# Split keys of a cross-attention: read back from DRAM in 8 transfers instead of 12, in 56 rows instead of 48

## The chip, the cores and the metric

The kernel is one program that runs on the 8 NeuronCores of a Trainium2 chip, each with its own data. Time is device microseconds (us) of the slowest core. The kernel before takes 178.96 us (median of 3 runs, 178.69 to 178.97).

## The reference, cut to what matters

The reference is a stack of two layers over `x` (2 x 128 rows x 128 features) and a context of 2 x 2048 rows. Each layer adds a cross-attention to the context, a mixing of the rows and a feed-forward part. The change touches the cross-attention of the second layer, which has 16 heads of 8 features each:

```python
q = _split_heads(query @ wq_k + wq_b, H)          # H = 16, dh = 8
k = _split_heads(key_in @ wk_k + wk_b, H)
v = _split_heads(value @ wv_k + wv_b, H)
logits = jnp.einsum('bhqd,bhkd->bhqk', q, k) / jnp.sqrt(jnp.asarray(dh, q.dtype))
neg = (1.0 - mask.astype(q.dtype)) * -1000000000.0
logits = logits + neg[:, None, :, :]
attn = jax.nn.softmax(logits, axis=-1)
attn = attn * group_prob[:, None, :, :]
out = jnp.einsum('bhqk,bhkd->bhqd', attn, v)
```

`q` is 128 x 8 for a head, `k` is 2048 x 8, so `logits` is 128 x 2048 for each of 16 heads.

## The kernel before, in words

**Sharing.** Cores 0 to 3 work on the first batch entry and cores 4 to 7 on the second. Each core computes everything for its entry up to the end and then its own 32 of 128 output columns. No core waits for another.

**The keys.** To come near f32's precision with matmuls in bf16, queries and keys are each split into three bf16 parts (0 the largest, 2 the rest). A head's logits are a sum over products of a query part and a key part. All products of a head stand under each other in the partitions and are summed by one matmul: 8 features x 6 products = 48 rows (`ROWS`), by the list `PRODUCTS` (query part, key part). The 2048 context rows are halved: half 0 stands in partitions 0 to 47 of the tile `keys` (memory `keys_space`), half 1 in partitions 64 to 111 (`TILE = 64`). In a partition stand 16 heads x 1024 context rows, 2 KB for a head.

**The way through DRAM.** Keys are computed with (head, feature) in 128 partitions and are needed with features in the partitions and heads along them. So SP (SyncE, the only queue that issues transfers here) stores each part of each half in the DRAM tensor `k_dram` (L260, six transfers), as [half, part, feature, head, context row], where one feature of one part is a row of 32 KB. It waits until all six have landed, and then reads them back (L266) in two groups: heads 0 to 3 (4096 elements a row, 8 KB) on the semaphore `keys_in0`, and heads 4 to 15 (12288 elements, 24 KB) on `keys_in1`. Within a group, for each half, `KEY_RUNS` lists three transfers: key parts 0, 1, 2 to 24 partitions, parts 0, 1 to 16 more and part 0 to 8 more. A transfer counts 16 on its semaphore when it is done.

**What follows on SP.** The same queue then issues the weights of the last stage, `wu`, `wd`, `bd` (L272 to L274) and `wg` (L279), which are used after the attention, and after the last matmul of scores the biases `bgu` (L283), which take the place of the keys.

**The queries.** POOL (GpSimd) builds 0/1 matrices `spread` at the start (L315, one instruction for each half and query part). PE (TensorE) multiplies them with the split queries (`spread_queries`, L1008), which puts each query part in the rows of its products, and ACT (ScalarE) copies the result to `queries`.

**The order on PE.** It is written out by hand. `scores(i, half)` (L1028) makes a head's logits in four matmuls; before head 0 it waits for `keys_in0`, before head 4 for `keys_in1`. Each engine runs its list in order, so what stands behind a waiting instruction waits too: scores of head 4 are asked for right after the first half of head 1's transposes (L1049). DVE (VectorE) masks and takes maxima (L723), ACT takes exponentials (L428), PE transposes them, ACT and POOL or DVE weight them (L437, L346, L735), and PE multiplies with the values (L1065). After the 16th head come self-attention and the mixture of experts.

Of the kernel before, what the change touches and what calls it, by code (L numbers as in the profile page):

```python
# [24 lines left out]
HALF = T // 2  # L25
HEADS, DH = 16, 8
PARTS = 3

PRODUCTS = ((0, 0), (0, 1), (0, 2), (1, 0), (1, 1), (2, 0))
KEY_RUNS = ((0, 3), (3, 2), (5, 1))  # L30
ROWS = len(PRODUCTS) * DH
TILE = 64
E0, I0 = 8, 64
# [85 lines left out]
def build(nc, a, out, k_dram):  # L119
    with ExitStack() as ctx:  # L120
# [3 lines left out]
        s = {name: ctx.enter_context(nc.semaphore(name)) for name in SIGNALS}  # L124
# [23 lines left out]
        keys = keys_space[:, :].bitcast(BF16).rearrange("p (h t) -> p h t", h=HEADS)  # L148
# [91 lines left out]
        @block.sync  # L240
        def _(sp):
            sp.dma_start(start[:, :], a["start"]).then_inc(s["start_in"], 16)
            sp.dma_start(first[:, :], a["first"]).then_inc(s["first_in"], 16)
            for half in range(2):
                at = slice(half * HALF, (half + 1) * HALF)
                sp.dma_start(ctx_t[:, at], a["ctx_t"][:, at]).then_inc(s[f"ctxt_in{half}"], 16)
                sp.dma_start(mask0[:, at].bitcast(I32), a["mask0"][:, at]).then_inc(s[f"mask0_in{half}"], 16)
            sp.dma_start(ctx_r, a["ctx_r"]).then_inc(s["ctxr_in"], 16)
            sp.dma_start(se[:, :, :], a["slots"]).then_inc(s["slots_in"], 16)
            sp.dma_start(second[:, :], a["second"]).then_inc(s["second_in"], 16)  # L250
            sp.dma_start(third[:, :], a["third"]).then_inc(s["third_in"], 16)
            sp.dma_start(mask1[:, :].bitcast(I32), a["mask1"]).then_inc(s["mask1_in"], 16)
            sp.dma_start(g_t[:, :, :], a["g_t"]).then_inc(s["g_in"], 16)


            for half in range(2):
                sp.wait_ge(s["k_parts"], half + 1)
                at = slice(half * HALF, (half + 1) * HALF)
                for p in range(PARTS):
                    sp.dma_start(k_dram[half, p].rearrange("d h t -> h d t"), k_parts[:, p, at]).then_inc(s["k_saved"], 16)  # L260
            sp.wait_ge(s["k_saved"], 16 * 2 * PARTS)
            for n, heads in enumerate((slice(0, FIRST_HEADS), slice(FIRST_HEADS, HEADS))):
                for tile in range(2):
                    for product, count in KEY_RUNS:
                        row = TILE * tile + DH * product
                        sp.dma_start(keys[row:row + DH * count, heads, :],  # L266
                                     k_dram[tile, 0:count, :, heads].rearrange("p d h t -> (p d) h t"))\
                          .then_inc(s[f"keys_in{n}"], 16)

            sp.wait_ge(s["s0_masked"], 4)  # L270
            sp.wait_ge(s["k_parts"], 2)
            sp.dma_start(wu, a["wu"]).then_inc(s["wu_in"], 16)  # L272
            sp.dma_start(wd, a["wd"]).then_inc(s["wd_in"], 16)
            sp.dma_start(bd, a["bd"]).then_inc(s["bd_in"], 16)  # L274

            sp.wait_ge(s["kp_psum"], 4)
            sp.wait_ge(s["vp_psum"], 4)
            sp.wait_ge(s["o0_psum"], 1)
            sp.dma_start(wg, a["wg"]).then_inc(s["wg_in"], 16)  # L279

            sp.wait_ge(s["scores_psum"], 2 * HEADS)
            for j in range(2):
                sp.dma_start(bias[j * SLOTS:(j + 1) * SLOTS], a["bgu"][j].unsqueeze(0).to_broadcast([SLOTS, PAIRS, 2, F1]))\  # L283
                  .then_inc(s["bias_in"], 16)
            sp.wait_ge(s["out_ready"], 1)
            sp.dma_start(out, y_out[:, :]).then_inc(s["out_saved"], 16)
            sp.wait_ge(s["out_saved"], 16)
# [3 lines left out]
        def _(pool):  # L291
# [19 lines left out]
            for tile in range(2):  # L311
                for r in range(PARTS):
                    at = [g for g, (q, _) in enumerate(PRODUCTS) if q == r]
                    base = TILE * tile + DH * at[0]
                    pool.tensor_scalar(spread[:, r, :, base:base + DH * len(at)].rearrange("q n (p d) -> q n p d", p=len(at)),  # L315
                                       w["select"].rearrange("q (n d) -> q n d", n=4).unsqueeze(2)
                                       .to_broadcast([128, 4, len(at), DH]), 1.0, 0.0, ALU.mult, ALU.add)\
                        .then_inc(s["spread_ready"], 1)
# [553 lines left out]
        def _(pe):  # L872
# [139 lines left out]
            def scores(i, half):  # L1012

                if half == 0:
                    if i == 0:
                        pe.wait_ge(s["keys_in0"], 16 * 2 * len(KEY_RUNS))
                    if i == FIRST_HEADS:
                        pe.wait_ge(s["keys_in1"], 16 * 2 * len(KEY_RUNS))
                    for n, heads in enumerate(QUERY_GROUPS):
                        if i == heads[0]:  # L1020
                            pe.wait_ge(s["queries_ready"], n + 1)
                if i == 0:
                    pe.wait_ge(s["v_copied"], 4)
                else:
                    pe.wait_ge(s["scores_masked"], 2 * i + half - 1)
                for tile in range(2):
                    rows = slice(TILE * tile, TILE * tile + ROWS)
                    ins = mm(ps[:, 2 * half + tile, :], queries[rows, i, :], keys[rows, i, half * 512:(half + 1) * 512],  # L1028
                             start=True, stop=True)
                ins.then_inc(s["scores_psum"], 1)  # L1030
# [50 lines left out]
            spread_queries(0)  # L1081
            spread_queries(1)
            scores(0, 0)
            scores(0, 1)
            for n in range(2, 5):
                spread_queries(n)
            scores(1, 0)
            keep_busy("first exponentials", 4)
            scores(1, 1)
# [232 lines left out]
```

## Time and profile before

| | |
|---|---|
| median of 3 runs | 178.96 us |
| profiled execution: span of the slowest core (core 3), first to last instruction | 176.9 us |
| median less span | 2.1 us |
| spans of all cores | 173.6 to 176.9 us |
| PE busy | 151.2 us (85%) |
| DVE / ACT / POOL busy | 68% / 50% / 35% |
| DMA keys_space<-k_dram on the chain that ended last | 19% of the span |
| PE's wait for these keys | 8.3 us, once |

The span is the profiled execution's own time as far as the trace has it; the runs are timed without a profile and take in what lies around the span. Section 2 of the page cuts the span in 40 slices of 4.42 us, and each digit is a busy share in tenths. The chain that ended last goes back from the last instruction to what released each step. The share of a DMA on it is time from issue to landing, and not time in which an engine waited.

### The profile page before, as it was taken

The numbers are of one execution on the slowest core, as the hardware profiler recorded it, in microseconds if no ns is written. First come the engines' busy times: TensorE is split into PE (matmuls) and PEld (weight loads), VectorE is DVE, ScalarE is ACT, GpSimd is POOL, SyncE is SP. The second block draws the span as 40 slices with busy tenths as digits, with TensorE's granted clock in tenths as the row PEclk, the third lists the DMA queues.
The fourth block names the chain that finished last, engine by engine and source line by source line (L and its number), as shares of the span: only waits on it lengthen the run. The fifth ranks groups of instructions, "written<-read, shape, count | busy, mean of one in ns | idle before, by whom it ended". The sixth has DMA issues, their size and how long they took to land.

```text
span 176.9 us, 3013 instructions; the slowest of 8 cores (173.6 to 176.9 us)
## 1 busy us (share of the span) xinstructions
PE 151.2 (85%) x1142; PEld 105.0 (59%) x1142; DVE 120.0 (68%) x267; ACT 88.1 (50%) x146; POOL 61.8 (35%) x65
## 2 busy tenths in 40 slices
PE   7799893679679994069999999999999986999994
PEld 7653782567567782046566565656667865545564
DVE  1348799486777459008989898998953435698761
ACT  2420991117303677026888888868951210574330
POOL 5200036150463017217667655576667101000000
PEclk9999999579975569557999999999999999699996
DMA  4999997749998989897200000000498000000000
GB/s 66 308 276 372 330 335 224 228 82 150 143 98 113 107 94 118 90 394 317 126 0 4 2 0 4 0 0 6 115 196 167 0 0 4 0 0 0 6 2 4
DMA packets 3823, 19.81 MB, mean 112 GB/s; under 512 B 672, under 2 KB 928, under 8 KB 2848
## 3 DMA queue, kind: packets, MB, share of 16 engines
q1 hardware_dynamic: 3808, 19.61, 49.1%
q8 instruction: 9, 0.15, 0.4%
q14 instruction: 6, 0.05, 0.1%
HBM read 18.02 MB, written 1.59 MB: 111 GB/s over the span
## 4 chain that ended last, share of the span: by engine, by line
PE 53%; DMA 28%; issue 6%; DVE 5%; SPq 4%; POOL 2%; ACT 1%; POOLq 0%; DVEq 0%
DMA keys_space<-k_dram 19%; PE ps L1049 18%; PE ps L1065 10%; DMA early<-in_mask 6%; PE ps L1028 5%; PE ps L1182 4%; SPq L266 3%; DMA k_dram<-saved 2%; PE ps L932 2%; PE ps L1075 2%; PE ps L1164 2%; PE ps L1209 2%; PE ps L1202 2%; PE ps L1191 2%; PE ps L1159 1%
## 5 line engine op out<-in xcount | busy, mean ns | idle before, releaser
L346 POOL TENSOR_TENSOR weighted<-pc,g_t 128x512 f32<-128x512 f32 x31 | 39.6, 1282 | 37.5 <-ACT pc L437 36.8
L1049 PE MATMUL ps<-start,lg 128*128 128x128 f32 x256 | 37.4, 293 | 0.0
L1049 PEld LDWEIGHTS ps<-start,lg 128*128 128x128 f32 x256 | 29.7, 149 | 8.4 <-issue 7.3
L428 ACT ACTIVATE lg<-lg,cols 128x2048 f32<-128x2048 f32 x16 | 32.0, 1998 | 3.5 <-DVE cols L723 3.5
L735 DVE TENSOR_TENSOR weighted<-ps,g_t 128x512 f32<-128x512 f32 x33 | 22.5, 690 | 7.5 <-PE ps L1049 6.3
L437 ACT ACTIVATE pc<-ps 128x512 f32<-128x512 f32 x31 | 18.3, 592 | 17.7 <-PE ps L1049 17.6
L723 DVE CUSTOM_DVE_ANT_1 lg<-ps,mask 128x1024 f32<-128x1024 f32 x16 | 19.5, 1217 | 10.7 <-PE ps L1049 8.1
L723 DVE CUSTOM_DVE_ANT_1 lg<-ps,mask,cols 128x1024 f32<-128x1024 f32 x16 | 20.4, 1276 | 1.6 <-PE ps L1028 1.3
L883 PE MATMUL ps<-ones 128*128 128x128 f32 x120 | 20.5, 331 | 1.0 <-POOL ones L304 1.0
L1028 PE MATMUL ps<-keys_space,queries 48*128 48x512 bf16 x64 | 13.6, 428 | 8.3 <-DMA keys_space<-k_dram 8.3
L883 PEld LDWEIGHTS ps<-ones 128*128 128x128 f32 x120 | 18.8, 240 | 2.3 <-issue 1.4
L1065 PE MATMUL ps<-weighted,v 128*32 128x256 f32 x256 | 19.7, 391 | 0.0
L1028 PEld LDWEIGHTS ps<-keys_space,queries 48*128 48x128 bf16 x64 | 3.0, 94 | 19.5 <-issue 10.2
L302 POOL TENSOR_TENSOR rstd<-ve,minus_half 128x1 f32<-128x1 f32 x6 | 3.3, 544 | 25.8 <-DVE ve L534 25.8
L322 POOL TENSOR_TENSOR saved<-early,saved 128x1024 bf16<-128x1024 f32 x2 | 4.2, 2122 | 17.4 <-ACT saved L386 17.4
L878 PE MATMUL ps<-start,xn 128*128 128x128 f32 x6 | 2.3, 378 | 8.7 <-DVE xn L538 8.7
L1065 PEld LDWEIGHTS ps<-weighted,v 128*32 128x32 f32 x256 | 5.5, 109 | 4.8 <-issue 4.0
L538 DVE TENSOR_SCALAR xn<-x,mv,rstd 128x128 f32<-128x128 f32 x5 | 7.2, 1440 | 1.5 <-POOL rstd L302 1.3
L423 ACT ACTIVATE queries<-ps 128x512 bf16<-128x512 f32 (+2 forms) x5 | 2.6, 510 | 10.5 <-PE ps L1008 10.5
L373 ACT ACTIVATE lg<-lg,cols 128x512 f32<-128x512 f32 x4 | 3.2, 804 | 7.3 <-DVE cols L592 7.3
L878 PEld LDWEIGHTS ps<-start,xn 128*128 128x128 f32 x6 | 0.9, 154 | 9.8 <-DVE xn L538 9.8
L501 ACT ACTIVATE weighted<-ps 128x256 f32<-128x256 f32 x8 | 3.1, 382 | 5.9 <-PE ps L1191 5.9
(230 smaller groups left out, 237.3 us busy)
## 6 DMA issues: line engine op xcount, KB each, us to landing
early<-in_wu SPq DMA_DIRECT2D x1, 2048.0 KB, 38.4
context<-in_wg SPq DMA_DIRECT2D x1, 2048.0 KB, 43.9
keys_space<-in_bgu SPq DMA_DIRECT2D x2, 1024.0 KB, 10.4
k_dram<-saved SPq DMA_DIRECT2D x6, 256.0 KB, 3.9
keys_space<-k_dram SPq DMA_DIRECT2D x2, 576.0 KB
context<-in_ctx_t SPq DMA_DIRECT2D x2, 512.0 KB, 8.0
early<-in_mask SPq DMA_DIRECT2D x2, 512.0 KB, 9.3
context<-in_ctx_r SPq DMA_DIRECT2D x1, 1024.0 KB, 12.6
```

The source lines that it names most:

```text
L266: sp.dma_start(keys[row:row + DH * count, heads, :], k_dram[tile, 0:count, :, heads].rearrange("p d h t -> (p d) h t"))\
L346: pool.tensor_tensor(weights[i // 2 % 2][:, 4 * q:4 * q + 4, i % 2, :], pc[:, n % COPIES, :].rearrange("p (c n) -> p c n", c=4), g_t[:, 4 ...
L428: act.activation(ring[i % 3], ring[i % 3], ACT.Exp, bias=mn[:, 2 * (i % 3) + 1:2 * (i % 3) + 2], scale=-1.0, accum_out=den1[:, i:i + 1]).t ...
L437: act.activation(pc[:, n % COPIES, :], ps[:, QUARTER_BANKS[i][q], :], ACT.Copy).then_inc(s["pt_copied"], 1)
L538: dve.tensor_scalar(xn[:, :], xin, mv[:, 0:1], rstd[:, :], ALU.subtract, ALU.mult).then_inc(s["xn_ready"], 1)
L723: dve.tensor_tensor_reduce(ring[i % 3].rearrange(quarters, r=2, f=2)[:, half], ps[:, 2 * half:2 * half + 2, :], mask1.rearrange(quarters, ...
L735: dve.tensor_tensor(weights[i // 2 % 2][:, 4 * q:4 * q + 4, i % 2, :], ps[:, QUARTER_BANKS[i][q], :].rearrange("p (c n) -> p c n", c=4), g ...
L883: mm(ps[:, bank, 0:128], ones[:, :], ones[:, :], start=True, stop=True)
L1028: ins = mm(ps[:, 2 * half + tile, :], queries[rows, i, :], keys[rows, i, half * 512:(half + 1) * 512], start=True, stop=True)
L1049: ins = tp(ps[:, bank, n * 128:(n + 1) * 128], ring[i % 3][:, c * 128:(c + 1) * 128], ident)
L1065: ins = mm(ps[32 * j:32 * j + 32, VALUE_BANKS[g], 0:256], v[:, c, 32 * (i // 4):32 * (i // 4) + 32], weights[g % 2][:, c, :, :].rearrange( ...
L1182: ins = mm(ps[64 * j:64 * j + 64, bank + p % 2, 0:F1], slots_t[:, 2 * p + j, :], weight[:, 2 * p + j, :], start=True, stop=True)
```

## The change

Key parts are paired with query parts in seven products, and not six: the pair (2, 1) is new, and (0, 2) moves to the front. So the rows of a half are: key part 2, and then three times key parts 0 and 1. Key parts 0 and 1 of a half lie behind each other in `k_dram` (16 rows of 32 KB), and one transfer reads them three times, by a source with a leading dimension of 3 copies and stride 0, into 48 partitions. A second transfer brings key part 2 to 8 partitions. A half has 56 rows: partitions 0 to 55, and 64 to 119.

```diff
-PRODUCTS = ((0, 0), (0, 1), (0, 2), (1, 0), (1, 1), (2, 0))
-KEY_RUNS = ((0, 3), (3, 2), (5, 1))
+PRODUCTS = ((0, 2), (0, 0), (0, 1), (1, 0), (1, 1), (2, 0), (2, 1))
+KEY_COPIES = 3
 ROWS = len(PRODUCTS) * DH
...
                 for tile in range(2):
-                    for product, count in KEY_RUNS:
-                        row = TILE * tile + DH * product
-                        sp.dma_start(keys[row:row + DH * count, heads, :],
-                                     k_dram[tile, 0:count, :, heads].rearrange("p d h t -> (p d) h t"))\
-                          .then_inc(s[f"keys_in{n}"], 16)
+                    row = TILE * tile
+                    sp.dma_start(keys[row + DH:row + ROWS, heads, :],
+                                 k_dram[tile, 0:2, :, heads].rearrange("p d h t -> (p d) h t").unsqueeze(0)
+                                 .to_broadcast([KEY_COPIES, 2 * DH, heads.stop - heads.start, HALF]))\
+                      .then_inc(s[f"keys_in{n}"], 16)
+                    sp.dma_start(keys[row:row + DH, heads, :], k_dram[tile, 2, :, heads]).then_inc(s[f"keys_in{n}"], 16)
...
                     if i == 0:
-                        pe.wait_ge(s["keys_in0"], 16 * 2 * len(KEY_RUNS))
+                        pe.wait_ge(s["keys_in0"], 16 * 4)
                     if i == FIRST_HEADS:
-                        pe.wait_ge(s["keys_in1"], 16 * 2 * len(KEY_RUNS))
+                        pe.wait_ge(s["keys_in1"], 16 * 4)
```

On SP's queue, from the second half of heads 0 to 3 to the first transfer of weights, this stands in the kernel before. A row is line, operation, destination<-source and the destination's shape; `keys_space` is the keys' memory, `early` the place of `wu`.

```order
L266 DMA keys_space<-k_dram 24x4096
L266 DMA keys_space<-k_dram 16x4096
L266 DMA keys_space<-k_dram 8x4096
L266 DMA keys_space<-k_dram 24x12288
L266 DMA keys_space<-k_dram 16x12288
L266 DMA keys_space<-k_dram 8x12288
L266 DMA keys_space<-k_dram 24x12288
L266 DMA keys_space<-k_dram 16x12288
L266 DMA keys_space<-k_dram 8x12288
L272 DMA early<-in_wu 128x4096
```

In the changed kernel the same place on SP, from the first transfer of keys on:

```order
L265 DMA keys_space<-k_dram 48x1x4096
L269 DMA keys_space<-k_dram 8x4096
L265 DMA keys_space<-k_dram 48x1x4096
L269 DMA keys_space<-k_dram 8x4096
L265 DMA keys_space<-k_dram 48x1x12288
L269 DMA keys_space<-k_dram 8x12288
L265 DMA keys_space<-k_dram 48x1x12288
L269 DMA keys_space<-k_dram 8x12288
L273 DMA early<-in_wu 128x4096
```

Three transfers to 24, 16 and 8 partitions became two, to 48 and 8. Nothing else changes its place on SP.

On POOL, between the first `rstd` and the first `saved`, the instructions that build `spread` differ in width (before, then after):

```order
L315 TENSOR_SCALAR spread<-first 128x4x24
L315 TENSOR_SCALAR spread<-first 128x4x16
L315 TENSOR_SCALAR spread<-first 128x4x8
L315 TENSOR_SCALAR spread<-first 128x4x24
L315 TENSOR_SCALAR spread<-first 128x4x16
L315 TENSOR_SCALAR spread<-first 128x4x8
```

```order
L316 TENSOR_SCALAR spread<-first 128x4x24
L316 TENSOR_SCALAR spread<-first 128x4x16 x2
L316 TENSOR_SCALAR spread<-first 128x4x24
L316 TENSOR_SCALAR spread<-first 128x4x16 x2
```

Two of six write 16 columns for each of four heads instead of 8. PE, DVE and ACT keep their instructions and their order; PE's scores contract 56 rows instead of 48.

## Rows read from the trace of the kernel before

**Rows 1.** The page: busy shares by engine, and slices of 4.42 us.

```profile
PE 151.2 (85%) x1142; PEld 105.0 (59%) x1142; DVE 120.0 (68%) x267; ACT 88.1 (50%) x146; POOL 61.8 (35%) x65
...
PE   7799893679679994069999999999999986999994
...
DVE  1348799486777459008989898998953435698761
ACT  2420991117303677026888888868951210574330
POOL 5200036150463017217667655576667101000000
...
DMA  4999997749998989897200000000498000000000
```

**Rows 2.** The chain that ended last, about the keys: start us, us, what.

```profile
32.86 4.21 DMA k_dram<-saved
...
37.09 0.39 SPq L266
...
42.29 34.27 DMA keys_space<-k_dram
...
76.61 0.61 PE ps L1028
```

**Rows 3.** Waits of PE from 60 to 82 us: in total, times, longest.

```profile
PE ps L1028 <- DMA keys_space<-k_dram: 8.3, 1, 8.3
```

**Rows 4.** Timeline of SP, 27.2 to 44.8 us: start us, us, engine, line, operation.

```profile
27.30 6.15 SPq L260 DMA_DIRECT2D k_dram<-saved  x6
37.09 5.64 SPq L266 DMA_DIRECT2D keys_space<-k_dram  x12
42.84 0.36 SPq L272 DMA_DIRECT2D early<-in_wu  x1
```

**Rows 5.** Timeline of PE and DVE, 44 to 82 us, the idle time before in brackets.

```profile
52.73 1.46 PE L1008 MATMUL ps<-q_split,spread 32*128 32x128 bf16 x12
...
54.12 1.04 PE L1028 MATMUL ps<-keys_space,queries 48*128 48x512 bf16 x4
...
67.96 0.39 PE L1028 MATMUL ps<-keys_space,queries 48*128 48x512 bf16 x2
...
71.06 0.07 DVE L723 DVE_READ_ACCUMULATOR2_ANT cols<- 128x1 f32 x1
...
76.61 0.61 PE L1028 MATMUL ps<-keys_space,queries 48*128 48x512 bf16 x2 [8.25 <-DMA keys_space<-k_dram]
```

**Rows 6.** The page: DMA packets by size.

```profile
DMA packets 3823, 19.81 MB, mean 112 GB/s; under 512 B 672, under 2 KB 928, under 8 KB 2848
```

**Rows 7.** The page: DMA issues, KB each, median us from issue to landing.

```profile
keys_space<-in_bgu SPq DMA_DIRECT2D x2, 1024.0 KB, 10.4
...
out<-y_out SPq DMA_DIRECT2D x1, 16.0 KB, 1.5
```

**Rows 8.** Windows: busy us of each engine (instructions), then TensorE's clock, DMA share, GB/s.

```profile
44.00:48.00 4.00, 2.94 (x24) 2.75 (x24) 2.95 (x9) 1.52 (x3) 1.55 (x2) 1.00 1.09 125
48.00:62.00 14.00, 12.18 (x82) 9.44 (x83) 9.01 (x26) 4.43 (x7) 5.27 (x3) 0.61 1.05 112
62.00:75.00 13.00, 6.34 (x39) 4.72 (x37) 7.08 (x13) 6.36 (x8) 5.02 (x4) 0.76 0.95 103
76.00:80.00 4.00, 3.39 (x14) 2.19 (x15) 0.74 (x1) 1.45 (x3) 1.03 (x1) 0.50 0.99 416
...
127.00:131.00 4.00, 4.00 (x43) 2.43 (x43) 2.55 (x4) 3.45 (x5) 2.09 (x2) 1.00 0.97 209
131.00:136.00 5.00, 5.00 (x67) 3.16 (x66) 2.74 (x5) 0.58 (x2) 4.90 (x10) 1.00 1.01 210
```

**Rows 9.** The lines L1028 and L315: duration ns min/median/max, first and last start.

```profile
L1028 PE MATMUL ps<-keys_space,queries x64: 386/387/631, 54.1 to 124.1; 48*128 48x512 bf16 x64
...
L315 POOL TENSOR_SCALAR spread<-first x6: 213/240/272, 6.5 to 7.5; 128x96 bf16<-128x96 f32 x2, 128x64 bf16<-128x64 f32 x2, 128x32 bf16<-128x32 f32 x2
```

## The prediction

> **What bounds the kernel now.** I read the page first: PE is busy 85% of the span, but its digits have a hole at 66 to 80 us (4, 0, 6), in whose middle DVE, ACT and POOL stand at 0, 0 and 2 too, while the DMA digits there are 9, 8 and 9 [rows 1]. So the end is set by PE's list, and the one place where PE is held by data is this hole. The chain of waits names what holds it: the stores of the keys land at 37.07 (32.86 + 4.21), SP issues the read-back from 37.09, the last of these transfers goes from 42.29 for 34.27 us, and the scores of head 4 start at 76.61, right behind it [rows 2]. PE's waits say how much of that is exposed: 8.3 us, once [rows 3]. Behind 76.61 the chain is PE's work. So each microsecond by which the second group of keys comes later than now moves the end by one, and at most some 8 us can be won by bringing it earlier.
>
> The first group (heads 0 to 3) is not exposed. Its first reader is the matmul at 54.12, released by the queries, which PE prepares from 52.73 on; the trace has no DMA wait there. PE then works on heads 0 to 3 to 68.35 (67.96 + 0.39), DVE to 71.13, and then everything waits [rows 5].
>
> **The change part by part.**
>
> *Issues.* Twelve issues of keys take 5.64 us on SP, 0.47 each [rows 4]. Eight take 3.8. The weights behind them are issued 1.9 us earlier; `wu` is issued at 42.84 and read only after the attention, beyond the chain's long run of PE work, so that is worth 0. The last key transfer is issued at 41 and not at 42.3, but it stands in a backlog of 34 us (42.29 to 76.56), so this is worth 0 as well. The stores ahead of it and their 4.21 us stay.
>
> *Bytes.* A partition gets 32 KB (8 in group one, 24 in group two). Before, 2 x 48 partitions get 3072 KB; now 2 x 56 get 3584 KB, 17% more.
>
> *How many DMA engines carry a transfer.* This is the term that decides. The page counts 672 packets under 512 B [rows 6]. The output, 16 KB in all [rows 7], has 128 rows of 128 B, which leaves 544, and small packets of no other transfer are there, so these are completion marks, one for each DMA engine that takes part. The 25 transfers other than the read-back have 64 or 128 partitions in SBUF: with 16 engines each that is 400. The 12 key transfers have the other 144, 36 for each three, and that is 12 + 16 + 8: 24 rows ran on 12 engines, 16 on 16, 8 on 8. So an engine takes equal shares of the outermost dimension, and the number is the largest up to 16 that divides it. The new big transfer has 48 rows outermost at its destination, but at its source the outermost dimension is 3 copies. An equal share of both sides exists for 3 engines, each with one copy of 16 rows. I take 3. No transfer of before has sides that disagree in this way, so the row does not prove it.
>
> The Trainium skill, "DMA: Bandwidth & Descriptors", section "Why a DMA increments its semaphore by 16 and not by 1", says that the number is the largest up to 16 that divides the slowest dimension of both access patterns, and its "Rules for kernel authors" warn of exactly a leading zero-stride broadcast of few copies. The trace agrees on the part it can show (the 144 marks). By this rule 3 engines carry the big transfers; by the destination alone it would be 16, which is rival 3.
>
> *What one engine then carries.* Engines 0 to 7 carried, for each half, 2 rows of the 24, 1 of the 16 and 1 of the 8: 4 rows of 32 KB, 256 KB for both halves. Now engines 0 to 2 carry 16 rows of the 48 for each half, 2 x 16 x 32 KB = 1024 KB, and one row of the 8, 64 KB: 1088 KB, or 1114 thousand bytes, 4.25 times as much. A queue is worked off in order, so group two is complete when the busiest engine is through.
>
> *At what rate.* Three rates of one engine stand in the windows [rows 8], each as GB/s by 16 engines. While the weights flow alone into 128 partitions at 76 to 80 us: 416 / 16 = 26.0. While the biases, one 16 KB source read 64 times, flow into 64 partitions, 127 to 136 us: 210 / 16 = 13.1. While the keys flow, 44 to 75 us: 103 to 125, thus 6.4 to 7.8, at a DMA share of about 1 (the engines were occupied, and slow). As a check, 256 KB (262 thousand bytes) at 6.8 GB/s is 38.5 us; the trace has 76.56 - 37.09 = 39.5. The nearest row to a source that is read several times into 48 neighbouring partitions is that of the biases: 13.1. The slow rate came with 16 engines crowding on 8 to 24 partitions; with three engines in 48 partitions two of them still meet. The ends are 26.0 and 6.8.
>
> The Trainium skill, "SBUF — State Buffer", section "Door 1: The DMA port swizzle", says that partitions 32 apart share a DMA port, and four neighbours one. By it, engine 0 (partitions 8 to 23) and engine 2 (40 to 55) walk through the same four ports in step and halve each other's rate, which is the 13.1; by partitions that did not meet it would be 26.0. The trace agrees as far as the 64-partition row is half of the 128-partition one (210 against 416).
>
> *The sum.* A fixed 1.5 us from issue to landing, as for the output [rows 7].
> Group two complete: 37.1 + 1114 / 13.1 (85.0) + 1.5 = 123.6 us, against 76.6 now. Nothing new hides it: PE, DVE, ACT and POOL are already out of work in the hole. +47.0 us.
> Group one: 2 x (16 x 8) + 16 = 272 KB on engine 0, 279 / 13.1 = 21.3, complete at 37.1 + 21.3 + 1.5 = 59.9 against 54.12. PE's first scores are 5.8 us late, but its work on heads 0 to 3 (14.2 us, and DVE's to 17.0) is then over by 77, long before 123.6: +0. The cover is the longer wait behind it; if group two did land at 76.6, these 5.8 us less the 8.3 of the hole would still be nothing. At 6.8 GB/s group one comes at 79.6, still covered by its own group two at 202.
> Weights: engines 0 to 2 carry their shares of `wu`, `wd`, `bd`, `wg` behind the keys, each 1/16 of 4736 KB, 303 thousand bytes, 11.7 us at 26: there at 136, while the attention's 100 us of PE work lie ahead of their reader. +0.
>
> *Matmuls.* 64 score matmuls contract 56 rows, not 48. Their median is 387 ns for 512 columns [rows 9]. If time grew with the rows, 64 x 387 / 6 = 4.1 us; it is set by columns as far as one instruction can tell, and no row shows a gain for fewer rows, so I take 0, ends 0 and 4.1. The copies and the spreading have the same shapes.
>
> *POOL.* L315 takes 213 to 272 ns at widths of 32 to 96 elements [rows 9]; two go from 32 to 64, under 0.12 us in all, done by 8 us and read at 52.73. 0.
>
> *TensorE's clock.* It is 0.50 (1.2 GHz) at 76 to 80 us, behind the hole [rows 8]; that is the lower of its two levels, so a longer hole can't restart PE lower. 0.
>
> The profiled execution: 176.9 + 47.0 = 223.9 us of span, and 2.1 around it (178.96 - 176.9, kept as it is) gives **226 us**.
>
> **The rivals.**
>
> 1. *Three engines at full rate.* Then 1114 / 26.0 = 42.8, group two at 81.4, +4.8: 184 us. For it: the key transfers' low rate may come from the crowd of up to 16 engines, and three don't make one. Against it: even 16 calm engines halved in 64 partitions.
> 2. *Three engines at the rate that keys have now*, 6.8: 1114 / 6.8 = 163.8, group two at 202.4, +125.8: 305 us. If what slows keys is how `k_dram` is read, this or something between is it. Against it: a pool of 112 GB/s [rows 8] would be left to three engines once the others have finished. Shared equally by 16 engines at 7, eight of them end their 303 thousand bytes of weights 43 us on, five their last 66 some 5 us later at 14, and the three have 745 left, 29 us at 26: group two at 116, +39, 218 us, which lies with my forecast.
> 3. *Sixteen engines, by the destination (the other side).* Then each of the 48-row transfers gives 3 rows to an engine and the 8-row one 1: the busiest engine carries 4 rows a half as before, 256 KB. At the old rate group two lands at 76.6: 179 us. If 48 partitions at a time are less crowded than 24 and then 16, it goes faster, until the hole of 8.3 us is gone: 171 us. The point from which this decides is the number of engines: with 16 the busiest has 4 rows a half as now, with 12 already 5.
> 4. The matmul term alone, in any case: up to +4.1.
>
> **How the numbers follow.** Three engines near half rate, or in a shared pool (215 to 240): 0.50, and I say 226. Rival 1 with what lies up to 215: 0.22. Rival 2, from 240 up: 0.16, mostly below 262. Rival 3: 0.12. The likeliest alone has 215 to 240; with the full-rate case below, and the lower part of rival 2, the range is 182 to 262, and what is left out is rival 3 and the far end of rival 2, under 2 in 10. This kernel's runs tell a difference of about 0.2% (0.4 us) from none. Faster: a good half of rival 3's share not slowed by its 17% more bytes, 0.06. Same: 0.03. Slower: 0.91.
>
> **What would show it.** Packets under 512 B: 128 + 400 + 4 x (3 + 8) = 572 if three engines carry the big transfers, 624 if sixteen. PE's wait for `keys_space` near 55 us instead of 8.3, and in front of it a first wait of some 6 us for group one. DMA share near 2 or 3 of 16 engines (0.1 to 0.2) for tens of microseconds once the weights are through. Work after head 4's scores unchanged at 100 us. I would be wrong in the step of the engines if the packets say 624, in the rate if group two lands far from 123.6, and in the matmuls if their median left 387 ns.

## The result and the profile after

| | before | after |
|---|---|---|
| median | 178.93 us (4 runs, 178.69 to 178.97) | 220.66 us (4 runs, 219.04 to 222.76) |
| ratio | 1 | 1.227, 95% interval 1.220 to 1.234 |
| span of the profiled execution | 176.9 us | 217.3 us |
| PE waits for keys | 8.3 us, once | 50.4 us, twice |
| packets under 512 B | 672 | 572 |

In some executions the cores of a die show a lower granted clock and the run is a few per cent longer; ratios leave such runs out, and so do times that name how many of the runs they rest on.

The change costs 41.7 us by the medians, and 40.4 by the spans of the two profiled executions. The forecast was 226 us.

The page of the changed kernel (busy us and share of the span; then busy tenths in slices, now of 5.43 us; last the DMA packets):

```profile
span 217.3 us, 3009 instructions; the slowest of 8 cores (213.8 to 217.3 us)
...
PE 147.8 (68%) x1142; PEld 101.0 (46%) x1142; DVE 119.7 (55%) x267; ACT 88.1 (41%) x146; POOL 61.9 (28%) x65
...
PE   7898927876006980000001999999999999699995
...
DVE  1557977557004474000000589999999644479971
...
DMA  5999965599898121112111100000000890000000
...
DMA packets 3755, 20.33 MB, mean 94 GB/s; under 512 B 572, under 2 KB 828, under 8 KB 2748
```

PE is as busy as before in microseconds (147.8, before 151.2) and less busy in share. The hole with one slice at 0 [rows 1] now has six for PE and for DVE, PE's from 81 to 114 us and DVE's a slice later, and a new one of two slices stands before it, at 54 to 65. The DMA digits are 1 or 2 through the big hole. Before they were 8 and 9 [rows 1]. So in the big hole few of the 16 DMA engines are at work, where before nearly all were.

The place where the time is lost, on PE's timeline of the slowest core (start us, us, engine, line, operation; the idle time before in brackets):

```profile
53.10 1.05 PE L1009 MATMUL ps<-q_split,spread 32*128 32x128 bf16 x11 [0.21 <-DVE q_split L695]
67.17 1.04 PE L1029 MATMUL ps<-keys_space,queries 56*128 56x512 bf16 x4 [13.02 <-DMA keys_space<-k_dram]
...
80.67 0.39 PE L1029 MATMUL ps<-keys_space,queries 56*128 56x512 bf16 x2 [0.15 <-DVE cols L724]
118.45 0.61 PE L1029 MATMUL ps<-keys_space,queries 56*128 56x512 bf16 x2 [37.40 <-DMA keys_space<-k_dram]
```

```profile
PE ps L1029 <- DMA keys_space<-k_dram: 50.4, 2, 37.4
```

Heads 0 to 3 are asked for at 54.15 (53.10 + 1.05) and their keys come at 67.1: a wait of 13.02 us that was not there before [rows 5]. PE is then through with what it has at 81.06 (80.67 + 0.39), 12.7 us later than the 68.35 of before, and the keys of heads 4 to 15 come at 118.4: 37.40 us of wait. The scores of head 4 start at 118.45 and not at 76.61, 41.8 us later. From there to the end it is 98.9 us (217.3 - 118.4), against 100.3 before. The whole of the loss stands ahead of head 4's scores. The other cores show the same: their scores of head 4 start between 113.9 and 118.5 us, where they started between 73.8 and 76.8.

The 56 rows cost nothing on PE. The line of the scores (duration min/median/max) has the median it had with 48 rows [rows 9]:

```profile
L1029 PE MATMUL ps<-keys_space,queries x64: 376/387/631, 67.2 to 166.3; 56*128 56x512 bf16 x64
```

The windows of the changed kernel (PE, weight load, DVE, ACT, POOL busy; then TensorE's clock, DMA share, GB/s) show how many DMA engines worked, and how fast:

```profile
44.00:58.00 14.00, 6.79 (x57) 5.61 (x55) 7.58 (x27) 2.64 (x5) 6.82 (x4) 0.94 0.98 167
58.00:66.00 8.00, 0.00 (x0) 0.00 (x0) 0.00 (x0) 0.00 (x0) 0.00 (x0) 0.50 0.99 209
71.00:80.00 9.00, 8.91 (x50) 6.64 (x48) 5.13 (x8) 6.19 (x9) 1.56 (x2) 0.68 0.19 60
82.00:91.00 9.00, 0.00 (x0) 0.00 (x0) 1.90 (x5) 1.22 (x3) 1.43 (x2) 0.58 0.18 55
98.00:115.00 17.00, 0.00 (x0) 0.00 (x0) 0.00 (x0) 0.00 (x0) 0.00 (x0) 0.50 0.17 51
```

From 82 to 91 us a DMA share of 0.18 is 2.9 of 16 engines, and they move 55 GB/s. Until 66 us all sixteen are occupied, but 209 GB/s is half of what they moved in the kernel before once the keys had gone [rows 8, 76 to 80 us].

### The profile page after: what moved, and what is told of

Its sections match the earlier page's. It is cut to its first block, busy times and chain, and to the rows that moved or that the text cites. A ratio compares the mean times of both kernels' runs of the same rounds, so it can differ in the third digit from the quotient of the medians.

```text
span 217.3 us, 3009 instructions; the slowest of 8 cores (213.8 to 217.3 us)
## 1 busy us (share of the span) xinstructions
PE 147.8 (68%) x1142; PEld 101.0 (46%) x1142; DVE 119.7 (55%) x267; ACT 88.1 (41%) x146; POOL 61.9 (28%) x65
## 4 chain that ended last, share of the span: by engine, by line
PE 48%; DMA 20%; another core or an unknown queue 17%; DVE 5%; issue 4%; SPq 2%; POOL 1%; ACT 0%; POOLq 0%; DVEq 0%
PE ps L1050 16%; DMA keys_space<-k_dram 13%; PE ps L1066 8%; PE ps L1029 5%; DMA early<-in_mask 5%; PE ps L1183 3%; PE ps L884 2%; DMA k_dram<-saved 2%; PE ps L933 2%; PE ps L1076 1%; PE ps L1009 1%; PE ps L1192 1%; PE ps L1203 1%; PE ps L1210 1%
## 5 line engine op out<-in xcount | busy, mean ns | idle before, releaser
L1029 PE MATMUL ps<-keys_space,queries 56*128 56x512 bf16 x64 | 13.5, 429 | 50.6 <-DMA keys_space<-k_dram 50.4
L1050 PE MATMUL ps<-start,lg 128*128 128x128 f32 x256 | 36.9, 290 | 0.1
L1050 PEld LDWEIGHTS ps<-start,lg 128*128 128x128 f32 x256 | 29.2, 147 | 8.6 <-issue 7.3
L1029 PEld LDWEIGHTS ps<-keys_space,queries 56*128 56x128 bf16 x64 | 3.0, 95 | 61.9 <-DMA keys_space<-k_dram 50.9
L907 PE MATMUL ps<-context,t 128*128 128x512 f32 x8 | 5.7, 847 | 0.5 <-DMA context<-in_ctx_t 0.4
```

What stands on the lines that cost most here:

```text
L907: mm(ps[:, q, :], t0[:, :], ctx_t[:, q * 512:(q + 1) * 512], start=True, stop=True).then_inc(s["s0_psum"], 1)
L1050: ins = tp(ps[:, bank, n * 128:(n + 1) * 128], ring[i % 3][:, c * 128:(c + 1) * 128], ident)
```

## Experiments

All ran beside the kernel before, whose median was then 178.04 us (first four) and 178.14 us (last three). "Lands" is the time of the last completion mark of a group of keys in the trace, on the slowest core where no other is named. Cores of one execution differ in it by 2 to 6 us, so a difference of less than that between two runs was read on all eight cores.

### 1. The copies inside the rows: 16 engines for the same 8 transfers

```diff
-                                 k_dram[tile, 0:2, :, heads].rearrange("p d h t -> (p d) h t").unsqueeze(0)
-                                 .to_broadcast([KEY_COPIES, 2 * DH, heads.stop - heads.start, HALF]))\
+                                 k_dram[tile, 0:2, :, heads].rearrange("p d h t -> (p d) h t").unsqueeze(1)
+                                 .to_broadcast([2 * DH, KEY_COPIES, heads.stop - heads.start, HALF]))\
```

On POOL, `spread` is written for rows that lie 3 apart (14 small instructions in place of 6), and PE waits for 14 of them.

> Same 8 transfers, same 56 rows, same bytes; only the source's copies stand inside its 16 rows (16 x 3 copies, not 3 copies x 16), and the rows of the query parts in spread follow. Theory E (the smaller outermost dimension sets the number of DMA engines, and the busiest engine sets the landing): 16 engines, packets under 512 B are 128 + 400 + 4 x (16 + 8) = 624; the busiest engine carries 256 KB as in the kernel before, in 8 partitions' groups at a time rather than 6 and 4, so group two lands between 60 and 77 us and the time is 171 to 179 us. Rival S (reading the same DRAM rows three times is what is slow): still above 205 us. Rival B (17% more bytes and 56 rows cost by themselves): 183 to 186 us.

Measured: 173.06 us (172.32 to 174.09), ratio to the kernel before 0.974, 95% interval 0.967 to 0.980. Group one lands at 46.2 us, group two at 69.2. Page, PE's timeline about head 4, and windows:

```profile
DMA packets 3807, 20.33 MB, mean 118 GB/s; under 512 B 624, under 2 KB 880, under 8 KB 2800
```

```profile
67.87 0.39 PE L1031 MATMUL ps<-keys_space,queries 56*128 56x512 bf16 x2
70.19 0.61 PE L1031 MATMUL ps<-keys_space,queries 56*128 56x512 bf16 x2 [1.93 <-DVE cols L726]
```

```profile
56.00:68.00 12.00, 11.74 (x90) 9.15 (x88) 8.32 (x14) 7.37 (x11) 1.64 (x2) 0.70 0.95 124
70.00:78.00 8.00, 7.82 (x46) 4.74 (x46) 5.62 (x12) 4.30 (x7) 5.15 (x5) 0.58 0.98 372
```

The packets are 624, those of sixteen engines. The same bytes from the same DRAM rows, each read three times, arrive 49 us earlier than in the changed kernel. So neither the repetition of the source nor the bytes made the loss, but how the repeated source is written down: its outermost dimension was 3. PE's wait for keys before head 4 is gone; what is left, 1.93 us, ends with DVE's maxima (L726). This version beats both kernels, by a margin over the kernel before whose interval is 2.0 to 3.3%. The gain is 5 us and not the whole 8.3 of the hole for two reasons. The scores of head 4 start at 70.19 and not at 76.61, 6.4 us earlier, since 1.93 us of wait remain. And on this core everything behind them takes 102.0 us against 100.3 before, with a granted clock below 1 in the last 32 us:

```profile
140.00:160.00 20.00, 18.23 (x119) 10.43 (x117) 15.73 (x38) 8.92 (x23) 0.55 (x1) 0.89 0.01 1
160.00:172.00 12.00, 9.97 (x92) 7.00 (x90) 5.27 (x17) 2.94 (x8) 0.00 (x0) 0.73 0.02 3
```

On core 0 of the same execution the two windows have 1.00 and 0.89, and the same stretch takes 99.0 us.

### 2. Seven products, nothing repeated

```diff
-                    sp.dma_start(keys[row + DH:row + ROWS, heads, :],
-                                 k_dram[tile, 0:2, :, heads].rearrange("p d h t -> (p d) h t").unsqueeze(0)
-                                 .to_broadcast([KEY_COPIES, 2 * DH, heads.stop - heads.start, HALF]))\
-                      .then_inc(s[f"keys_in{n}"], 16)
+                    for copy in range(KEY_COPIES):
+                        at = row + DH + 2 * DH * copy
+                        sp.dma_start(keys[at:at + 2 * DH, heads, :],
+                                     k_dram[tile, 0:2, :, heads].rearrange("p d h t -> (p d) h t"))\
+                          .then_inc(s[f"keys_in{n}"], 16)
```

PE waits for `16 * 8` on both semaphores, as a group now has eight transfers.

> Seven products in 56 rows, but no repeated source: per half three transfers of 16 rows and one of 8, so 16 transfers. Packets under 512 B: 128 + 400 + 4 x (3 x 16 + 8) = 752. Theory E: the busiest engine carries 4 rows a half as before (256 KB), group two lands at 75 to 80 us, 177 to 183 us in all. Rival B: the bytes set it, 17% more of 38.5 us is 6.5 us, about 185 us. Rival that 56 rows cost PE time (64 x 65 ns): the 48- and 56-row medians differ and 4 us come after head 4.

Measured: 179.21 us (1 of 2 runs; the other 191.37). Span 177.4. Group two lands at 77.4 us:

```profile
DMA packets 3935, 20.33 MB, mean 115 GB/s; under 512 B 752, under 2 KB 1008, under 8 KB 2928
```

```profile
77.47 0.61 PE L1030 MATMUL ps<-keys_space,queries 56*128 56x512 bf16 x2 [8.48 <-DMA keys_space<-k_dram]
```

17% more bytes and four more transfers than before move group two by 0.8 us (0.7 in the mean of the eight cores). The busiest engine carries 256 KB here as in the kernel before, and the landing is that of before, not one of 17% more bytes. The rival of the bytes (185 us) falls, though by one run. So does that of the 56 rows: their matmuls have a median of 387 ns here too, and from head 4's scores to the end it is 100.0 us.

Experiment 1 has the same 16 engines, the same bytes and the same 256 KB on the busiest engine, and its group two lands 8 us earlier (69.2 against 77.4). So the load of the busiest engine does not set the landing by itself. What differs is how many partitions a transfer fills, 48 in place of 16, and with it the number of transfers; that this is the reason was not tested by itself.

### 3. Three engines, but never 32 partitions apart

Products are ordered by key part, and each transfer fills 24 partitions from 8 rows. `spread` is built for each product by itself, and PE waits for `16 * 6`:

```diff
-PRODUCTS = ((0, 2), (0, 0), (0, 1), (1, 0), (1, 1), (2, 0), (2, 1))
+PRODUCTS = ((0, 2), (0, 0), (1, 0), (2, 0), (0, 1), (1, 1), (2, 1))
...
-                    sp.dma_start(keys[row + DH:row + ROWS, heads, :],
-                                 k_dram[tile, 0:2, :, heads].rearrange("p d h t -> (p d) h t").unsqueeze(0)
-                                 .to_broadcast([KEY_COPIES, 2 * DH, heads.stop - heads.start, HALF]))\
-                      .then_inc(s[f"keys_in{n}"], 16)
+                    for p in range(2):
+                        at = row + DH + KEY_COPIES * DH * p
+                        sp.dma_start(keys[at:at + KEY_COPIES * DH, heads, :],
+                                     k_dram[tile, p, :, heads].unsqueeze(0)
+                                     .to_broadcast([KEY_COPIES, DH, heads.stop - heads.start, HALF]))\
+                          .then_inc(s[f"keys_in{n}"], 16)
```

> As the changed kernel three engines carry all repeated rows (1024 KB each), the source is repeated three times, but each transfer now fills 24 partitions (key part 0 to three query parts, then key part 1), so the three engines write 8 partitions apart and never 32 apart. 12 transfers, packets under 512 B 128 + 400 + 4 x (3 + 3 + 8) = 584. Theory P (two engines that write partitions 32 apart halve each other): all three run as engine 1 seemed to, group two at 95 to 100 us, 197 to 203 us. Rival S (repeated source slow) or a rate per engine whatever it writes: group two at 115 to 122 us, 217 to 224 us.

Measured: 200.92 us (1 of 2 runs; the other 205.22). The profile is of the other run, in which one core took 203.4 us and the rest 196.2 to 199.0; the rows are from core 0 (197.1 us). Group one lands at 57.9, group two at 98.3 us.

```profile
DMA packets 3767, 20.33 MB, mean 100 GB/s; under 512 B 584, under 2 KB 840, under 8 KB 2760
```

```profile
57.91 1.03 PE L1029 MATMUL ps<-keys_space,queries 56*128 56x512 bf16 x4 [5.04 <-DMA keys_space<-k_dram]
...
98.38 0.61 PE L1029 MATMUL ps<-keys_space,queries 56*128 56x512 bf16 x2 [26.98 <-DMA keys_space<-k_dram]
```

```profile
76.00:94.00 18.00, 0.00 (x0) 0.00 (x0) 0.00 (x0) 0.00 (x0) 0.00 (x0) 0.50 0.19 78
```

584 marks: three engines again, 14 for each three transfers. The load of an engine is that of the changed kernel, 1088 KB, and the source is read three times at once just the same. What differs is the partitions that the three write at a time (8 apart and not 16), with two transfers of 24 partitions in place of one of 48, and they move 78 GB/s (26.0 each) in place of 55. Group two lands 20 us earlier. So some 20 of the 42 us are due to the partitions that the three engines write at the same time, and the rest to there being only three, with the weights beside them at first. In the changed kernel engines 0 and 2 write partitions 32 apart. That it is this pair that meets fits the packets shown below, where two of the three are slow, but no run moved that pair alone.

The Trainium skill, "SBUF — State Buffer", section "Door 1: The DMA port swizzle", has partitions 32 apart on one port; this run agrees, as far as two layouts of the destination can tell.

### 4. The changed kernel with the weights late

```diff
+            sp.wait_ge(s["keys_in1"], 16 * 4)
             sp.wait_ge(s["s0_masked"], 4)
             sp.wait_ge(s["k_parts"], 2)
             sp.dma_start(wu, a["wu"]).then_inc(s["wu_in"], 16)
```

> The changed kernel, but SP issues the weights wu, wd, bd and wg only when the second group of keys has landed. Theory C (for the first 30 us the other engines' weights slow the three key engines as well): group one lands at 54 to 58 us and not at 67, group two at 105 to 110 us and not at 118, 208 to 213 us in all. Rival (weights and keys don't disturb each other): within 1 us of the changed kernel, 219 to 222 us. The weights themselves land some 15 us behind the keys, still ahead of their reader.

Measured: 212.9 and 213.6 us (2 of 3 runs; the third 223.9), ratio 1.200, 95% interval 1.194 to 1.206; span 211.1. Group one lands at 59.5, group two between 107.7 and 110.9 by core. On the slowest core:

```profile
59.56 1.04 PE L1030 MATMUL ps<-keys_space,queries 56*128 56x512 bf16 x4 [2.78 <-DMA keys_space<-k_dram]
...
110.91 0.61 PE L1030 MATMUL ps<-keys_space,queries 56*128 56x512 bf16 x2 [37.97 <-DMA keys_space<-k_dram]
```

```profile
44.00:58.00 14.00, 9.74 (x65) 8.52 (x63) 7.20 (x28) 2.64 (x5) 6.81 (x4) 0.74 0.25 56
62.00:74.00 12.00, 10.69 (x72) 7.89 (x70) 8.25 (x13) 8.69 (x11) 3.18 (x3) 0.75 0.20 59
```

With no weights beside it, group one takes what the forecast gave it (59.9). Its 279 thousand bytes on the busiest engine in 21.0 us (59.5 - 37.0 - 1.5) are 13.3 GB/s. In the changed kernel it came 7.6 us later, and this run puts that on the weights. The rival (weights and keys don't disturb each other, 219 to 222 us) falls. Group one came 1.5 us later than I had expected here, group two up to 0.9 us later, and one of the two times is 0.6 us above its range.

The 13.3 is not the rate of engines that only meet each other, for group one still had company. In the packets of this run's slowest core, five other engines carry their rows of key part 2 for group two from 42.2 to 48.3 us (24 KB in 1.7 to 3.5 us). Until they are through, the three engines need up to 1.5 us for 8 KB, and behind them 0.3 to 0.65 us.

### 5. The kernel before with the weights late

The same wait in the kernel before.

> The kernel before (12 transfers, 48 rows), but SP issues wu, wd, bd and wg only when the second group of keys has landed. Asks what holds the keys of the kernel before to 6.8 GB/s an engine. Theory D (the destinations: four engines write the same few partitions, whatever else runs): group two lands at 74 to 77 us as before, no change, 177 to 180 us. Theory C (weights on the other engines slow the key engines): group two lands at 62 to 68 us, the hole of 8 us on PE goes, 171 to 174 us.

Measured: 174.96 us (3 of 4 runs 174.65 to 174.99, the fourth 179.14), ratio 0.986, 95% interval 0.978 to 0.993. Group two lands at 73.6 us on the slowest core:

```profile
73.69 0.61 PE L1029 MATMUL ps<-keys_space,queries 48*128 48x512 bf16 x2 [4.69 <-DMA keys_space<-k_dram]
```

```profile
48.00:62.00 14.00, 11.31 (x76) 9.13 (x77) 8.83 (x25) 4.23 (x7) 6.13 (x3) 0.58 0.79 86
```

Both theories missed. The keys come 3 us earlier (1.6 to 4.7 us core by core, 3.4 in the mean), and the end comes 3.2 us earlier, about one for one. The wait of 8.3 us becomes 4.69. So the weights cost the kernel before 3 us, and the greater part of its low rate is there without them: 262 thousand bytes in 34.5 us (73.6 - 37.6 - 1.5) are 7.6 GB/s, where the same working gives 6.9 before.

### 6. Copies inside and weights late, beside copies inside alone

> Copies inside the rows (8 transfers, 16 engines), and the weights issued only when the second group of keys has landed. Theory C: group two lands some 5 to 10 us earlier than the 69 of the version with copies inside, PE's remaining wait of 2 us before head 4 goes, 170 to 172.5 us. Theory D: group two within 2 us of 69 and no change against that version (173 us). The weights then land at 75 to 85 us, far ahead of their reader, so a loss would have to come from nowhere in this account.

> The version with copies inside the rows once more, beside the two others on the same chip: 172 to 174.5 us, group two at 68 to 70 us, 624 packets under 512 B.

Measured: 173.13 us (171.85 to 173.87), ratio 0.975, interval 0.965 to 0.986, with the weights late; 172.80 us (172.26 to 174.46), ratio 0.976, interval 0.966 to 0.985, without that. Group two lands at 64.8 to 67.3 us, by core (65.6 on the slowest), against 67.8 to 70.7. With the weights late (PE, then SP issuing `wu`):

```profile
69.70 0.39 PE L1032 MATMUL ps<-keys_space,queries 56*128 56x512 bf16 x2
72.02 0.61 PE L1032 MATMUL ps<-keys_space,queries 56*128 56x512 bf16 x2 [1.93 <-DVE cols L727]
```

```profile
65.59 0.37 SPq L274 DMA_DIRECT2D early<-in_wu  x1
```

Copies inside alone:

```profile
70.15 0.39 PE L1031 MATMUL ps<-keys_space,queries 56*128 56x512 bf16 x2 [1.49 <-DMA keys_space<-k_dram]
```

The keys come some 3 us earlier, less than the 5 to 10 that I expected, and no gain is seen: the two medians differ by 0.3 us, and the runs of each spread over 2 us. Before head 4 PE now waits for DVE, for 1.93 us, with the keys there 6 us before. Without the weights late, the keys came last on two of eight cores only, as in the row above. So moving the weights buys nothing that these runs can tell, once the keys are nearly off the path.

## Why the prediction was right, and where it missed

**What bounds the kernel: held.** A microsecond later on group two was a microsecond at the end, in the changed kernel (41.8 at head 4's scores, 41.7 in the median) and in experiment 5 (3.0 and 3.2 the other way). PE waited 50.4 us for keys where some 55 were forecast, and the weights of engines 0 to 2 landed by 130 us, far ahead of their reader, as said.

**The number of engines: held.** 572 marks as forecast for three engines, 624 when the outermost dimensions are 48 and 16. This was the step that the rows of before could not prove. Rival 3 (sixteen engines by the destination) falls. Its time, 171 to 179 us, is what experiment 1 reached by another spelling. By the Trainium skill's rule ("DMA: Bandwidth & Descriptors", section "Why a DMA increments its semaphore by 16 and not by 1") the slowest dimensions of both sides count; the marks of the runs with (3, 48), (3, 24), (16, 48) and (16, 16) all agree.

**Group two, 123.6 forecast, 118.4 measured: the rate was mis-sized.** The term was 1114 / 13.1 = 85.0 us. From group one to group two the busiest engine moves 836 thousand bytes (2 x 16 x 24 KB and 2 x 24 KB) in 51.3 us: 16.3 GB/s, and not 13.1. I took two engines that meet to halve each other all the time. The packet records of the trace show that they do so only part of the time: from 71.6 us on, with the weights gone, packets of 24 KB take 0.91 us on one engine, and on the other two 1.9 us for one to three rows and 0.9 to 1.5 for the next ones. A reading that would fit is that one of the two crosses to the next four partitions ahead of the other, so that they part for a row or two; no run tested it. Rival 1 (full rate, 184) is what one of three engines did from then on; the slowest sets the landing.

**Group one, 59.9 forecast, 67.1 measured: a term was left out.** I let the weights run beside the keys at no cost. Experiment 4 takes them away, and group one lands at 59.5. That this is the 59.9 of the forecast is in part luck: the two engines run at 16.6 GB/s by themselves (836 thousand bytes in 50.3 us, group two in experiment 4 on core 2), and it was the crowd of key part 2, which the forecast didn't count either, that brought group one's average down to 13.3. Since the first wait is covered by the second, this step was +0 as said, but it pushed group two too: without the weights group two lands 4.3 to 8.6 us earlier, core by core, 6.6 in the mean.

**The nearness of 226 to 221 is partly luck.** On core 2, which is the slowest of the changed kernel, group two was forecast at 123.6, lands at 109.8 with the weights late and at 118.4 with them. So the rate was too low by 20% and made the forecast 13.8 us too late, and the crowd of the weights, not counted, gave 8.6 of them back. With experiment 4's own times the sum is 37.0 + 21.0 + 1.5 + 50.3 + 7.6 = 117.4; this is fitted after the fact and proves nothing, but shows that the terms suffice.

**Rival 2 (the keys' rate belongs to reading `k_dram`): falls.** Three engines read it at 26.0 GB/s each in experiment 3. The shared pool, its milder form at 218 us, came near the result for another reason: the weights of the other engines were through by 72 us and not by 85 (DMA digits of 1 and 2 from there on), and after them two of the three key engines did not reach 26.

**Matmuls, POOL, issues: held.** 387 ns at 56 rows. The eight key issues took 5.1 us (36.71 to 41.82) and not the 3.8 forecast, 0.7 to 0.85 for one with a repeated source against 0.47; nothing waited for them.

**The clock: held.** It is at 0.50 (1.2 GHz) in the hole and behind it, and the stretch from head 4's scores to the end was not longer than before.

## What to carry to other kernels

The bytes of the busiest DMA engine bound a transfer more than its bytes in all, so count engines before bytes or transfers: put a dimension that 16 divides outermost on both sides, and a repeat of the source inside it. The rate of that engine is a second term, and not a constant: it went from 26 GB/s to under 7 here, by which partitions were written at the same time and by what ran beside. Once other small packets are subtracted (here 128 of the output), the packets under 512 B on the page count the engines; here 624 against 572 is 173 us against 221 with the same 8 transfers. And before a hole on the busiest engine is filled by fewer or earlier transfers, ask what it waits for next: here it was DVE, 1.9 us, and moving other traffic away was worth 3 us before that and nothing that could be seen after.

## What the runs showed that I had not expected

*An issue that takes 16 us.* On SP in the changed kernel (start us, us, engine, line, operation):

```profile
36.71 0.85 SPq L265 DMA_DIRECT2D keys_space<-k_dram  x1
37.60 0.41 SPq L269 DMA_DIRECT2D keys_space<-k_dram  x1
...
42.82 0.43 SPq L275 DMA_DIRECT2D saved<-in_bd  x1
43.36 16.07 SPq L280 DMA_DIRECT2D context<-in_wg  x1
```

The issue of `wg` took 0.36 us before, 7.2 us in experiment 3, and 0.36 again with copies inside. So its two long times stand where three engines held a long backlog of keys. That is not all of it, for with the weights late and no keys left it still took 1.96 us (experiment 4) and 1.58 (experiment 6). Nothing stood behind it on SP until the biases, so it cost nothing here, but a queue with more to do would have been held. Its cause was not tried by itself.

*A few crowded engines go with slow others.* Weights for 128 partitions moved at 416 GB/s alone [rows 8]; all sixteen engines together moved 209 while three of them carried keys, and 103 to 124 with the keys of the kernel before and of experiment 1. Why engines that write other partitions are held too was not settled. Nor was why sixteen engines with 48 partitions before them, and no weights, still took until 65.6 us for 256 KB each (262 thousand bytes in 65.6 - 37.5 - 1.5 us, 9.9 GB/s) in experiment 6.
